# Sums of squared queries by column groups and transposes in an attention tower

**Trace summary.** How to read it: one execution, slowest core, us unless ns; L and a number is a source line. 1 busy time by engine, 2 the same in 40 slices (tenths; PEclk the granted TensorE clock), 3 DMA queues, 4 the chain that set the end, 5 groups by cost and what they waited for, 6 DMA issues and landing times.

```text
span 363.1 us, 8277 instructions; the slowest of 8 cores (357.9 to 363.1 us)
## 1 busy us (share of the span) xinstructions
PE 305.7 (84%) x2923; PEld 217.9 (60%) x2923; DVE 265.4 (73%) x805; ACT 243.5 (67%) x618; POOL 201.8 (56%) x178
## 2 busy tenths in 40 slices
PE   2795357999696799997999999898998898997965
PEld 1795353464365476674777756676775686774622
DVE  5799997834756763987677468979968776677576
ACT  4697363134977585894756689877789988279224
POOL 6499990071499285389267626946672964063020
PEclk9999999977775685886888678799999878899978
DMA  7994012730232243433344216332343243166000
GB/s 182 291 293 139 0 69 86 59 25 3 58 60 59 60 89 80 37 86 60 60 82 66 58 38 81 60 88 58 89 89 84 64 90 88 31 117 102 16 29 29
DMA packets 76689, 28.63 MB, mean 79 GB/s; under 512 B 72404, under 2 KB 74712, under 8 KB 76520
## 3 DMA queue, kind: packets, MB, share of 16 engines
q1 hardware_dynamic: 76504, 28.07, 37.5%
q10 hardware_dynamic: 144, 0.03, 0.0%
HBM read 9.21 MB, written 2.10 MB: 31 GB/s over the span
## 4 chain that ended last, share of the span: by engine, by line
PE 42%; DVE 20%; ACT 12%; issue 8%; POOL 4%; DMA 1%; SPq 1%; DVEq 0%; ACTq 0%; POOLq 0%
PE bank L1536 10%; PE bank L1608 6%; PE bank L1550 4%; DVE i_scaled L1819 4%; PE bank L1497 4%; PE bank L1478 3%; ACT i_e L1686 3%; PE bank L1559 3%; DVE i_g L2042 3%; PE bank L1638 2%; ACT turning L1781 2%; ACT i_kt L1736 1%; ACT i_qt L1731 1%; PE bank L515 1%; PE bank L1568 1%
## 5 line engine op out<-in xcount | busy, mean ns | idle before, releaser
L1447 POOL TENSOR_TENSOR k_w<-i_e,k_w 128x512 f16<-128x512 f32 x64 | 74.0, 1159 | 83.3 <-ACT k_w L1703 78.2
L1686 ACT ACTIVATE i_e<-bank,i_nb,i_rq 128x256 f32<-128x256 f32 x128 | 71.1, 565 | 9.0 <-DVE i_scaled L1819 9.0
L1819 DVE TENSOR_SCALAR_CACHE_REDUCE i_scaled<-bank,i_nrq,i_nru 128x256 f32<-128x256 f32 x128 | 64.0, 538 | 1.5 <-PE bank L1478 1.5
L1536 PE MATMUL bank<-k_w,i_xnt 128*128 128x512 f16 x192 | 57.3, 445 | 7.1 <-DVE i_xnt L1903 5.8
L1497 PEld LDWEIGHTS bank<-i_v,k_w 128*128 128x128 f16 x768 | 32.5, 105 | 16.5 <-issue 14.5
L1703 ACT ACTIVATE k_w<-i_e 128x512 f16<-128x512 f32 x64 | 40.2, 629 | 1.5
L1497 PE MATMUL bank<-i_v,k_w 128*128 128x64 f16 x768 | 37.2, 203 | 4.3 <-DVE d_w_t L1846 4.1
L1536 PEld LDWEIGHTS bank<-k_w,i_xnt 128*128 128x128 f16 x192 | 19.7, 110 | 31.0 <-issue 18.5
L1608 PE MATMUL bank<-k_wo,d_w_t 128*128 128x256 f32 x128 | 35.8, 427 | 0.0
L1478 PE MATMUL bank<-i_kt,i_qt 64*128 64x256 f16 x384 | 32.2, 311 | 0.0
L1550 PE MATMUL bank<-i_xnt,k_w 128*128 128x256 f16 x192 | 27.2, 302 | 4.6 <-DVE i_v L1925 2.7
(11 more groups left out here) (276 smaller groups left out, 662.6 us busy)
## 6 DMA issues: line engine op xcount, KB each, us to landing
k_w<-wkv SPq DMA_DIRECT2D x2, 1024.0 KB, 14.5
d_w_t<-wqk_t SPq DMA_DIRECT2D x1, 2048.0 KB, 23.3
k_w<-wq SPq DMA_DIRECT2D x1, 1024.0 KB, 8.7
k_wo<-wo SPq DMA_DIRECT2D x1, 1024.0 KB, 25.5
tokens<-turning SPq DMA_DIRECT2D x4, 256.0 KB, 2.1
k_w<-k_w SPq DMA_TRANSPOSE x64, 2.8
out<-x_all SPq DMA_DIRECT2D x4, 256.0 KB, 2.3
x_all<-tokens SPq DMA_DIRECT2D x16, 48.0 KB
```

The costliest lines, as they stand in the source:

```text
L1447: pool.tensor_tensor(lo, e[h % EXP_BUFS][:, :, :], hi, ALU.subtract).then_inc(s["plo_ready"], 1)
L1536: last = mm(bank[:, :], xnt16[:, i, c, t * P:(t + 1) * P], wt.w16[j][:, c, col:col + 512], start=(n == 0), stop=(n == 5))
L1686: run(e[h % EXP_BUFS][:, t, :], score_bank(b, h)[:, t * SEQ:(t + 1) * SEQ], ACT.Exp, scale=rq[b.parity][:, t, h:h + 1], bias=nb[:, t, h:h ...
L1819: ts(scaled[t][:, :], score_bank(b, h)[:, t * SEQ:(t + 1) * SEQ], nrq[:, t, h:h + 1], nru[:, t, h:h + 1], ALU.mult, ALU.min, accum_out=nb[ ...
```

**Starting point.**

| what | before |
|---|---|
| time, median of 3 runs | 365.48 us (364.34 to 367.64) |
| profiled execution: its time, and the span of its slowest core | 364.93 us, 363.1 us |
| TensorE busy (PE) | 305.7 us, 84% |
| VectorE busy (DVE) | 265.4 us, 73% |
| ScalarE busy (ACT) | 243.5 us, 67% |
| GpSimd busy (POOL) | 201.8 us, 56% |
| chain that ended last | PE 42%, DVE 20%, ACT 12%, issue 8%, POOL 4% |
| L1559 (job `rs`) in that chain | 2.9% of the span |
| mean granted clock of the core | 0.857 |
| PEclk, 40 slices of 9.1 us | `9999999977775685886888678799999878899978` |

**Computes.**

```python
def _rmsnorm(t, gamma, scale):
    normed = t * jax.lax.rsqrt(jnp.mean(t * t, axis=-1, keepdims=True) + 1e-08)
    return normed * scale * gamma
...
q = xn @ Wq
k, v = jnp.split(xn @ Wkv, 2, axis=-1)
q, k, v = (to_heads(q), to_heads(k), to_heads(v))
q = _rmsnorm(q, q_gamma, scale)
k = _rmsnorm(k, k_gamma, scale)
dots = jnp.einsum('bhid,bhjd->bhij', q, k)
attn = jax.nn.softmax(dots, axis=-1)
out = jnp.einsum('bhij,bhjd->bhid', attn, v)
```

**Change tried.** The job `rs` makes four products in place of eight. The stationary operand is a slice of 32 columns of `head_blocks` (16 of one head, 16 of the other), the moving one 256 columns of squares, and each pair of heads writes its own 32 partitions of the bank. VectorE copies this to a new tile `rowsum`, a new job `rt` turns it by two transposes, and the scaling reads every sixteenth column. GpSimd's root waits for `rt`, one slot later in images 1 to 3. Job `pc` uses transposes where it multiplied by the identity.

```diff
--- before.py
+++ after.py
@@ -910,15 +910,15 @@
 
 
 FIRST_FRONT = [("xt", -3, "dve"), ("k00", -1, "act"), ("k01", -1, "act"), ("qt0", 0, "dve"), ("qt1", 0, "dve"),
-               ("u", 1, "dve"), ("rs0", 1, "dve"), ("kt0", 2, "dve"), ("v00", 2, "dve"), ("v01", 3, "dve"),
+               ("u", 1, "dve"), ("rs0", 1, "dve"), ("rt0", 2, "dve"), ("kt0", 2, "dve"), ("v00", 2, "dve"), ("v01", 3, "dve"),
                ("kt1", 4, "dve"), ("k10", 5, "act"), ("k11", 5, "act"), ("qt2", 6, "dve"), ("qt3", 6, "dve"),
-               ("v10", 7, "dve"), ("rs1", 8, "dve"), ("v11", 8, "dve"), ("kt2", 9, "dve"), ("kt3", 10, "dve")]
+               ("v10", 7, "dve"), ("rs1", 8, "dve"), ("v11", 8, "dve"), ("rt1", 9, "dve"), ("kt2", 9, "dve"), ("kt3", 10, "dve")]
 
 NEXT_FRONT = [("lc", -4, "act"), ("xt", -4, "dve"), ("k00", -3, "act"), ("k01", -2, "act"), ("qt0", 2, "dve"),
               ("qt1", 3, "dve"), ("u", 3, "dve"), ("v00", 4, "dve"), ("rs0", 4, "dve"), ("v01", 5, "dve"),
-              ("pc", 5, "dve"), ("kt0", 6, "dve"), ("k10", 6, "act"), ("xb", 7, "dve"), ("k11", 7, "act"),
+              ("pc", 5, "dve"), ("rt0", 5, "dve"), ("kt0", 6, "dve"), ("k10", 6, "act"), ("xb", 7, "dve"), ("k11", 7, "act"),
               ("v10", 8, "dve"), ("kt1", 8, "dve"), ("qt2", 9, "dve"), ("qt3", 10, "dve"), ("v11", 11, "dve"),
-              ("rs1", 11, "dve"), ("kt2", 13, "dve"), ("kt3", 14, "dve")]
+              ("rs1", 11, "dve"), ("rt1", 12, "dve"), ("kt2", 13, "dve"), ("kt3", 14, "dve")]
 CLASS_JOBS = ("lc", "pc", "xb")
 LAST_FRONT = [("lc", -4, "act"), ("pc", -1, "dve"), ("xb", 0, "dve")]
 FRONTS = [FIRST_FRONT] + [NEXT_FRONT] * (BATCHES - 1) + [LAST_FRONT]
@@ -926,7 +926,7 @@
 SUM_SLOTS = [(0, 0, 5, 6)] + [(-2, -1, 7, 8)] * (BATCHES - 1) + [()]
 
 RK_SLOTS = [(0, 6)] + [(0, 9)] * (BATCHES - 1)
-RQ_SLOTS = [(2, 10)] + [(5, 12)] * (BATCHES - 1)
+RQ_SLOTS = [(2, 10)] + [(6, 13)] * (BATCHES - 1)
 SCALE_SLOTS = [(1, 7)] + [(3, 10)] * (BATCHES - 1)
 
 LC_SLOTS = [10] + [11] * (BATCHES - 1) + [None]
@@ -1234,6 +1234,7 @@
         ks = sb("ks", [P, TT, INNER])
         sq = two("sq", [P, 512])
         qsq = two("qsq", [P, 2, SEQ])
+        rowsum = sb("rowsum", [P, SEQ])
         ss = sb("ss", [P, 2, TT, HEADS])
         rk = sb("rk", [P, TT, HEADS])
         rq = two("rq", [P, TT, HEADS])
@@ -1403,7 +1404,7 @@
             def root(b, half, which, dst, ready):
 
                 if which:
-                    front.wait_copied(pool, b, f"rs{half}")
+                    front.wait_copied(pool, b, f"rt{half}")
                 else:
                     wait(pool, s["mean_ready"], b, 2, half + 1)
                 heads_of = slice(half * 8, half * 8 + 8)
@@ -1553,11 +1554,15 @@
 
                     half = int(name[2])
                     wait(pe, s["qsquare_ready"], b, 4, 2 * half + 2)
+                    lo = DH - WIDE // 2
+                    for pair in range(4):
+                        last = mm(bank[pair * WIDE:(pair + 1) * WIDE, 0:SEQ], wt.head_blocks[:, lo:lo + WIDE],
+                                  qsq[pair // 2][:, pair % 2, :], start=True, stop=True)
+                elif name[:2] == "rt":
+
+                    front.wait_copied(pe, b, f"rs{name[2]}")
                     for t in range(TT):
-                        for pair in range(4):
-                            lo = t * 8 + 2 * pair
-                            last = mm(bank[:, lo:lo + 2], qsq[pair // 2][:, pair % 2, t * P:(t + 1) * P],
-                                      wt.head_blocks[:, 0:P:DH], start=True, stop=True)
+                        last = tr(bank[:, t * P:(t + 1) * P], rowsum[:, t * P:(t + 1) * P], ident[:, :])
                 elif name[:2] == "kt":
 
                     j = int(name[2])
@@ -1576,8 +1581,8 @@
 
                     wait(pe, s["cp_ready"], own, 1, 1)
                     for t in range(TT):
-                        last = mm(bank[:, t * HEADS:(t + 1) * HEADS], cp[:, t * P:(t + 1) * P],
-                                  ident[0:HEADS, 0:HEADS], start=True, stop=True)
+                        last = tr(bank[:, t * HEADS:(t + 1) * HEADS], cp[:, t * P:(t + 1) * P],
+                                  ident[0:HEADS, 0:HEADS])
                 elif name == "xb":
 
                     front.wait_copied(pe, b, "pc")
@@ -1911,8 +1916,16 @@
                                                        ALU.subtract).then_inc(s["value_weights_split"], 1)
                         return
                 elif name[:2] == "rs":
+
+                    if name == "rs1":
+                        front.wait_ready(dve, b, "rt0")
+                    elif b.add:
+                        front.wait_ready(dve, b + -1, "rt1")
+                    ins = nc.vector.tensor_copy(rowsum[:, :], bank[:, 0:SEQ])
+                elif name[:2] == "rt":
                     half = int(name[2])
-                    ins = ts(ss[:, 1, :, half * 8:half * 8 + 8], bank[:, 0:TT * 8].rearrange("p (t h) -> p t h", t=TT),
+                    ins = ts(ss[:, 1, :, half * 8:half * 8 + 8],
+                             bank[:, 0:TT * P:HEADS].rearrange("p (t h) -> p t h", t=TT),
                              wt.rms_scale[:, 1:2], RMS_EPS, ALU.mult, ALU.add)
                 elif name == "u":
                     ins = nc.vector.tensor_copy(u[par][:, :, :].rearrange("p t h -> p (t h)"), bank[:, 0:TT * 2 * HEADS])
```

**After the run.** New time over old: 1.0106, so slower.

The changed kernel took 370.29 us (median of 4 runs, 368.03 to 370.83) against 364.91 us of the kernel before beside it: ratio 1.0106, 95% interval 1.0059 to 1.0153. It is slower by about 1%. On another chip, seven runs gave 367.83 us against 365.72 us, ratio 1.0074 (1.0044 to 1.0104). The medians are of all executions, while each ratio compares only those in which neither half of the chip ran slower at a lower clock, so the two can differ a little.

What follows compares the result with a forecast made beforehand. TensorE was taken to hold the order of the work, with its clock counting too. Minus 2 (sums), minus 1.5 (class probabilities), minus 4 (clock), plus 2 (bank wait): about 5.5 us faster, 360 us, range 353 to 367.

Steps and rivals of the forecast that it cites:

- The new products take 1.2 to 1.8 us, so a job gains 0 to 0.5 us: Query sums on TensorE: four wide products replace eight, two transposes add 0.3 us; directly 2 us gained in all.
- What a job saves reaches the end: TensorE's query-sum jobs: TensorE holds the order of work, so the direct saving, 2 us in all, counts whole.
- The transposes for the class token's probabilities gain 1.5 us: Class probabilities, two products of 0.96 us: may gain 0.4 us four times, 1.5 us in all.
- The clock gives 4 us back, since the dips stand behind 2 us of products with two columns: TensorE's clock behind the query sums: two thirds of the dips go, giving 6 us, of which 4 us reach the end.
- The new job's wait for the bank costs 2 us, and the rest hides: New transpose job behind the value job: 0.5 to 1 us in three images; VectorE's copy and GpSimd's later root hide.
- The other side, 370 us: Column groups run in turn, clock dips stay, each new copy wait idles TensorE 1 us; slower by over 1%: 0.14.

**Why the prediction was wrong.**

The kernel was forecast 5.5 us faster, at 360 us, with a range of 353 to 367 us. It was slower by 1.06% (370.29 us). The main cause is the new transpose job on TensorE: its two transposes, and the waits for VectorE that it brings into a rotation of two PSUM banks. Without that job, and all else of the change kept, the kernel took 363.12 us, 0.9% less than before; with it 367.83 us on the same chip, 0.7% more. VectorE's copy of the sums, the job and GpSimd's later root put into the old kernel, products unchanged, cost 11 us. A second part is not the job's: in the profiled execution the changed kernel was level with the old one 40 us before the end and then ended 2.0 us behind it (middle core); the two cores whose clock stayed at 1.00 there lost nothing in that stretch, the six at 0.83 or less 1 to 6 us. The kernel without the job loses 4.5 us there too.

- **The new products take 1.2 to 1.8 us, so a job gains 0 to 0.5 us.** Mis-sized. They took 0.64 to 0.74 us in seven jobs of eight on a core, 1.1 us in one at a lower clock, instead of 1.8 to 2.5 us. At the rate that the forecast took from the output projection, 3.54 us for sixteen f32 instructions of 256 columns, eight would need 1.8 us one behind the other at a granted clock of 1.00, where the products took 0.64 us; the four column groups ran side by side. The two transposes were put at 0.3 us and took 0.5. Even so a job came out some 0.9 us shorter. The Trainium skill, "TensorE: Matmul & The Clock Gate", section "Why this matters for your kernels", states a speedup of 2.38 for three tiles of 32 stationary columns, with 512 moving ones. Here 1.8 by 0.64 gives an estimate of 2.8 for four, with 256 moving ones.
- **What a job saves reaches the end.** The forecast let the direct saving reach the end whole. The products save some 1.4 us a job, eight times, 11 us. With the products alone, cores of low clock (a mean below 0.88) finished 3.7 us earlier and those of high clock (above 0.905) no earlier (+1.1 us). Much of the rest turned into waits: on cores of low clock TensorE waited 35 us with the products alone and 28 us before.
- **The transposes for the class token's probabilities gain 1.5 us.** No gain is seen: alone, the ratio to before was 1.0121 (0.9987 to 1.0255).
- **The clock gives 4 us back, since the dips stand behind 2 us of products with two columns.** This step failed, and with it the reason given for the dips. In two kernels that kept the old products, of about 2 us each, no core had a dip behind the job at 190 to 206 us: the clock stayed at 0.81 on two cores and at 1.00 on fourteen. And the changed kernel, run again, had a dip to 0.52 on one core behind its job of 0.67 us. In its first profiled execution the dip near 205 us, which the kernel before had on seven of eight cores, was gone on all, but one near 230 us was longer: 0.63, 0.50 and 0.50 in three stretches of 3 us, where before it was 0.81, 0.54 and 0.76. That one isn't the new job's either: without the job it stood at 0.50 for 9 us. The mean clock of the middle core was 0.857 before and 0.855 after, so nothing came back. The dips were read off a clock line whose slices are 9.1 us long, too long to tell what a dip of 3 to 6 us follows. What does bring them stays open.
- **The new job's wait for the bank costs 2 us, and the rest hides.** This step failed too, and on it the sum fell: with the job the kernel took 4.7 us more than without it on the same chip. The place of the wait was right, behind the value job in images 1 to 3, and it lasted 1.3 us each time, 3.8 us in all. Beside it stood 3.2 us of waiting for VectorE's copy of the sums, which the forecast left out, and 8 times 0.5 us for the transposes. Part of these waits only took the place of others: TensorE's waits in all were 41 us a core with the job and 38 without it. The wait for the copy alone is not the cause: a kernel whose transposes didn't wait for it waited for the bank instead, 5.5 us, and took 370.93 us. Moving the second transpose job one slot later didn't help, ratio 1.0336 to the kernel before on that chip. That VectorE's copy and GpSimd's later root nearly hide, as forecast, fits but isn't shown by itself: without the transpose job cores of low clock stood 2.5 us under the kernel before, with the products alone 3.7 us, on two chips.
- **The other side, 370 us**, was named by the groups running in turn, dips that stay, and 1 us of idling at each wait. Its time came true, and of its three reasons the first is wrong, as the groups ran together; dips went at one place and grew at another; and waits of 1 us and more stood at the new job, as it said.

The Trainium skill, "TensorEngine Tiling (Array Packing)", section "PSUM Bottleneck", says that after a fourfold speedup by tiling the copy out of PSUM may become the bottleneck. Here TensorE did wait at the new job for VectorE's copies out of PSUM, 7.0 us on one core, but the speedup isn't what brought these waits: with the old products, and only the copy and the transposes added, a core waited 5.3 us at the same two places.

What stays open: the job's price is put, as an estimate, at 4 us of its own work and 3 us of added waits, but its place among the banks was not tested by itself; a third bank for it was not tried. The profiled execution of the changed kernel also had two cores at a clock of 0.81 or less from 304 us on, and its slowest core was 5.2 us longer where the middle one was 2.0 us longer. Whether the change brings about the lower clock at the end is not known.

**What to carry to other kernels.**

Before trading many short products for few wide ones and a transpose, count the trips between engines: in a pipeline whose jobs share two banks, one more job that must wait for a copy, eight times a core, cost 5 us here, more than products three times as short gave. Price it as its own work and the change in all waits together, since a new wait partly takes the place of another. And a dip of the clock behind a job isn't yet the job's: look at other cores and other variants that run the same job, and at whether the dip is there too.

**What the hardware showed that I had not expected.**

- Four f32 products with 32 stationary columns each, in four column groups and with 256 moving columns, took 0.64 us together at a granted clock of 1.00 and 0.74 us at 0.81.
- Cores that run the same program at the same time differ in the clock granted: in one execution 353.2 us at a mean clock of 0.926 and 363.6 us at 0.839. The two lower ones had 0.81 where the others had 1.00, from about 76 to 235 us. The Trainium skill, "TensorE: Matmul & The Clock Gate", section "Why this matters for your kernels", has the advice to expect a clock of 13/16 when at least three cores of a die are busy. The 0.81 agrees, but with all eight cores busy some kept 1.00.
- Taking TensorE's wait for a copy away, by letting its transposes read a constant, didn't make the kernel faster: 370.93 us where the kernel with the wait took 367.83 us.
- The same two-column products, 2 us a job, had a clock of 0.50 to 0.63 behind them on seven cores of one execution, and an unchanged 0.81 or 1.00 on its eighth and on all sixteen of two executions of other kernels on another chip.
